# Rounding a sigmoid to 16 bits: one GpSimd operation with a minimum, or two additions with the minimum in VectorE's product

### What does this kernel compute?

```python
def act_qdq(x):
    qmax = 2.0 ** 15 - 1.0
    scale = jnp.maximum(jnp.max(jnp.abs(x)) / qmax, 1e-12)
    return jnp.clip(jnp.round(x / scale), -qmax - 1.0, qmax) * scale

def fixed_qdq_u16(x):
    scale = 1.0 / 65536.0
    return jnp.clip(jnp.round(x / scale), 0.0, 65535.0) * scale

x = act_qdq(x)
up = act_qdq(x @ lpbq_dequant(w_up).T)
gate = act_qdq(x @ lpbq_dequant(w_gate).T)
sig = fixed_qdq_u16(jax.nn.sigmoid(gate))
gate = act_qdq(gate * sig)
o = act_qdq(gate * up)
return o @ lpbq_dequant(w_down).T
```

### Which lines change?

GpSimd adds 192 and takes it off again, in two operations with a wait between them, and no longer takes the minimum; VectorE's product takes the minimum of the sigmoid with 65535/65536, in the place where it subtracted 192.

```diff
             def sixteen(cc, f):
 
-                pool.wait_ge(sig_ready, cc * KF + f + 1)
+                u = cc * KF + f
+                pool.wait_ge(sig_ready, u + 1)
                 sg = sig[:, f % 3, :]
                 apart(pool)
-                pool.tensor_scalar(sg, sg, 65535.0 / 65536.0, ROUND16, ALU.min, ALU.add).then_inc(n_ready, 1)
+                pool.tensor_scalar(sg, sg, ROUND16, 1.0, ALU.add, ALU.mult).then_inc(pool_step, 1)
+                pool.wait_ge(pool_step, u + 1)
+                apart(pool)
+                pool.tensor_scalar(sg, sg, -ROUND16, 1.0, ALU.add, ALU.mult).then_inc(n_ready, 1)
...
             def gated(cc, f, u):
                 dve.wait_ge(n_ready, u + 1)
-                dve.scalar_tensor_tensor(out=unit(G, f, cc), in0=sig[:, f % 3, :], scalar=ROUND16, in1=gq[f],
-                                         op0=ALU.subtract, op1=ALU.mult).then_inc(g2_ready, 1)
+                dve.scalar_tensor_tensor(out=unit(G, f, cc), in0=sig[:, f % 3, :], scalar=65535.0 / 65536.0, in1=gq[f],
+                                         op0=ALU.min, op1=ALU.mult).then_inc(g2_ready, 1)
```

### Where does the old version spend its time?

The page is one execution under the profiler, slowest core; times in us unless marked ns, Lnnn a source line. Parts: engine busy times, 40 slices in busy tenths (PEclk is TensorE's granted clock), DMA queues, the critical chain, the costliest instruction groups (busy, mean ns, idle before and its releaser), DMA issues.

```text
span 845.8 us, 16256 instructions
## 1 busy us (share of the span) xinstructions
PE 637.5 (75%) x5592; PEld 486.1 (57%) x5593; DVE 538.9 (64%) x1171; ACT 413.1 (49%) x645; POOL 195.9 (23%) x205
## 2 busy tenths in 40 slices
PE   4258777895799960089668998898998795369996
PEld 4246656674444420078556676676776573269995
DVE  8648767557633899945356677777676663535553
ACT  8336848463544996434146455555554542012221
POOL 2063838300000993000000100101101000035663
PEclk9669999998799985589888999999999996569999
DMA  8810000000000000000660000000000032023330
GB/s 220 235 22 3 2 2 3 2 2 1 1 0 0 0 0 0 0 1 0 243 204 1 14 14 2 12 12 0 0 0 25 1 125 76 25 63 99 103 96 27
DMA packets 28661, 34.58 MB, mean 41 GB/s; under 512 B 6130, under 2 KB 23796, under 8 KB 28484
## 3 DMA queue, kind: packets, MB, share of 16 engines
q1 hardware_dynamic: 25668, 25.79, 10.2%
q0 software_dynamic: 2944, 8.13, 3.1%
HBM read 25.72 MB, written 7.47 MB: 39 GB/s over the span
## 4 chain that ended last, share of the span: by engine, by line
PE 51%; DVE 24%; issue 7%; ACT 6%; POOL 6%; SPq 4%; DMA 1%; DVEq 1%; ACTq 0%; POOLq 0%
PE PS L1955 6%; PE PS L2197 5%; PE PS L1990 5%; PE PS L2207 5%; DVE negm L1566 4%; PE PS L2029 4%; PE PS L2111 3%; PE PS L2097 2%; PE PS L2085 2%; PE PS L2059 2%; PE PS L2099 2%; DVE arena L1383 2%; PE PS L1832 2%; PE PS L2044 1%; DVE neg L1227 1%
## 5 line engine op out<-in xcount | busy, mean ns | idle before, releaser
L1566 DVE TENSOR_REDUCE negm<-PS 128x2 f32<-128x512 f32 x128 | 86.6, 685 | 13.6 <-PE PS L2085 13.3
L1955 PE MATMUL PS<-zT,wspace 128*128 (+1 forms) x192 | 84.8, 604 | 2.8 <-DVE zT L1364 2.8
L637 POOL TENSOR_SCALAR sig<-sig 128x512 f32<-128x512 f32 x24 | 47.6, 1984 | 119.9 <-ACT sig L933 118.1
L1023 ACT ACTIVATE pt_more<-PS 128x512 f32<-128x512 f32 x64 | 38.1, 597 | 59.8 <-PE PS L2099 58.9
L2097 PE MATMUL PS<-arena 96*128 96x256 bf16 x256 | 64.8, 279 | 2.6 <-ACT sig L1023 1.8
L1955 PEld LDWEIGHTS PS<-zT,wspace 128*128 128x128 f32 x192 | 37.1, 194 | 49.2 <-issue 40.4
L2099 PE MATMUL PS<-sig,select_row 96*128 96x256 bf16 x256 | 64.5, 278 | 0.0
L843 ACT ACTIVATE sig<-PS 128x512 f32<-128x512 f32 x64 | 38.4, 600 | 44.5 <-PE PS L1884 44.5
L2085 PE MATMUL PS<-arena 96*128 96x256 bf16 x256 | 49.8, 278 | 10.6 <-DVE negm L1566 8.5
L1227 DVE TENSOR_REDUCE neg<-PS 128x4 f32<-128x512 f32 x64 | 43.8, 684 | 21.4 <-PE PS L1852 21.2
L1832 PE MATMUL PS<-identb,wspace 128*96 128x128 bf16 x352 | 27.8, 237 | 36.2 <-POOL wspace L618 13.6
(11 more groups left out here) (297 smaller groups left out, 1634.4 us busy)
## 6 DMA issues: line engine op xcount, KB each, us to landing
arena<-in_L_ffn_W_dram SPq DMA_DIRECT2D x2, 4096.0 KB, 20.9
zT<-in_ctx_dram SPq DMA_DIRECT2D x4, 512.0 KB, 9.5
X<-in_x_dram SPq DMA_DIRECT2D x4, 512.0 KB, 10.2
rows_zx<-X SPq DMA_DIRECT2D x4, 512.0 KB, 3.7
rows_zx<-zT SPq DMA_DIRECT2D x4, 512.0 KB, 3.0
arena<-work SPq DMA_DIRECT2D x4, 400.0 KB
sig<-in_ctx_dram SPq DMA_DIRECT2D x4, 256.0 KB, 2.7
work<-in_ctx_dram SPq DMA_DIRECT2D x4, 256.0 KB, 2.7
```

The source lines that it names most:

```text
L637: pool.tensor_scalar(sg, sg, 65535.0 / 65536.0, ROUND16, ALU.min, ALU.add).then_inc(n_ready, 1)
L1566: dve.tensor_reduce(negm[:, :, h], s_bank[h % 2], AX.X, ALU.max, negate=True).then_inc(max_done, 1)
L1955: ins = pe.matmul(PS[:, f, :], wT[:, k, P * f:P * f + P], zT[:, k, ds(cc * CH, CH)], start=(k == 0), stop=(k == KD - 1))
```

### How long did it take before?

| what | value |
|---|---|
| median of 3 runs | 853.57 us (851.24 to 854.62) |
| the profiled execution, its own time | 847.58 us |
| its span in the profile | 845.8 us |
| granted TensorE clock, mean | 0.891 |
| PE busy | 637.5 us (75%) |
| DVE (VectorE) busy | 538.9 us (64%) |
| ACT (ScalarE) busy | 413.1 us (49%) |
| POOL (GpSimd) busy | 195.9 us (23%) |
| chain that ended last, by engine | PE 51%, DVE 24%, issue 7%, ACT 6%, POOL 6% |

### What was expected?

The prediction took GpSimd's rounding to pace the 2.00 us period, with VectorE pacing after the change. Savings of 2.3 + 1.8 us and a little from GpSimd's later end, about 4.3 us, gave 849.3 us, range 846.0 to 853.0.

### What happened to the run time?

The edit saved 0.66% of the run time.

The changed kernel takes 846.26 us (median of 7 runs, 841.7 to 849.65) against 851.24 us for the kernel before (7 runs, 848.36 to 854.62). The ratio is 0.9934, with a 95% interval of 0.9907 to 0.9961: faster by 0.66%, which on 851.24 us is 5.6 us, between 3.3 and 7.9 us. The two medians differ by 4.98 us, inside that interval.

What follows compares the result with a forecast made beforehand.

Steps and rivals of the forecast that it cites:

- That GpSimd set the pace: In the loop's 2.00 us period, GpSimd's rounding of 1946 ns ends the chain of waits, so its gains reach the end.
- That two additions take about 1.5 us: On GpSimd, two additions of about 0.66 us each, a wait of some 0.1 us and the usual gap make about 1.5 us.
- the minimum is what is slow: In GpSimd's old minimum-and-addition, the minimum seems slow, as an addition times one over 128x576 takes only 739 ns.
- The first four units: Products at the stage's start, 2.50 us apart before, come about 1.9 us apart, so four units save about 2.3 us.
- What was to come on top from the end of the stage: A little saving from the later end of GpSimd, added to 2.3 + 1.8 to reach about 4.3 us.
- I take half.: In the loop, a period of 1.80 us would save 3.6 us over some 18 units; the prediction counts 1.8 us.
- The forecast's way to a slower kernel: Short GpSimd operations and product delay each other: product 1.2 us, period 2.3 us, 860 us; slower by over 0.5%: chance 0.08.

### Why was the prediction right in its direction and short in its size?

**The main cause.** In the kernel before, GpSimd's rounding of the sigmoid set a pace of 2.00 us per unit of 128x512 in the loop, 1.92 us of work and a gap of 0.08 us. The change replaces its one long operation by two short ones, 0.62 and 0.86 us, so VectorE, with the gating product and two maxima, and ScalarE set the pace at 1.80 us. The stage shrank from 53.76 to 47.63 us, by 6.13 us; the whole kernel became faster by 0.66% (interval 0.39 to 0.93%). Three runs show it from three sides: with GpSimd's operation alone replaced by one addition times one, the stage took 47.51 us and the kernel 0.77% less; with VectorE's half alone, 53.74 us; with the old slow operation shortened to 448 of 512 columns, 48.85 us, at a period of 1.79 us.

**That GpSimd set the pace** was right, and the run with 448 columns is what shows it, since VectorE was without idle time in the loop before as well, but for 0.76 us ahead of its first product.

**That two additions take about 1.5 us** was near enough: 0.62 + 0.15 + 0.86 = 1.63 us, of which 0.24 us is the second one's wait for VectorE's product. It rested on a row of the same form elsewhere in the kernel, an addition times one over 576 columns in 739 ns. The reason given, that the minimum is what is slow, was too narrow, and the forecast of a fast operation did not depend on it. Minimum then addition, addition then minimum and minimum then multiplication take 1.92 us (2.16 us in one of them, which also meets a product), and so do two additions in one operation. The fast form is the pair of addition and multiplication.

**The first four units, forecast to save 2.3 us at 1.9 us apart,** saved 1.97 us: the products came 2.02, 1.96 and 2.25 us apart. The forecast took 2.50 us before from the rows without saying why it was not 2.00: GpSimd's operation was itself stretched to 2.43 us there by the product. What was to come on top from the end of the stage, 0.2 us in the sum, was 0.60 us.

**The step that failed: "I take half."** The prediction saw that the product took 0.89 us in the loop and 0.69 us in the first units, did not know how much of the 0.20 us would go, and counted 1.8 of 3.6 us. All of it went: the period fell from 2.01 to 1.80 us, which saved 3.56 us over 17 periods. The trace before pointed to it. An engine that is paced by another should show idle time; VectorE showed none in the steady loop, so slack could only sit inside an instruction, and the only one that had grown, by just the 0.20 us between 2.00 and 1.80, was the product, the one that meets GpSimd's operation. That it would not be held up anew by the short operations was not to be read there, and the changed kernel shows it: the product takes 0.69 us. With this term at 3.6 us the forecast saving of 4.3 us would have been 6.1 us; the stage saved 6.13 us. That this sum then agrees so well is partly luck, since the first units gave 0.3 us less and the end 0.4 us more than their terms.

The whole time alone could not show this miss, as 4.3 us lies within the measured 3.3 to 7.9 us; the stage does. The base was also high: the median of 3 runs was 853.57 us, that of 7 runs 851.24. Of the 3.0 us between the forecast of 849.3 us and the measured 846.26 us, 2.3 us are the base.

**The forecast's way to a slower kernel,** that fast GpSimd operations and the product hold each other up until the product takes 1.2 us, is half true. They do: GpSimd's second addition takes 0.86 us instead of 0.62, and one product, the third, took 1.14 us. But in the loop GpSimd has 0.17 us of idle time left in each unit even so, and the product stays at 0.69 us, as it starts 0.47 us after the first addition and 0.31 us before the second (302.38 us, beside 301.91 and 302.69).

### What carries over to other kernels?

When two engines both look full in the same period, compare each group's length with its length where it runs undisturbed. An engine that has a stretched instruction and no idle time may still be the follower; here shortening the other engine's work gave the whole stretch back. Look at the first units by themselves too, where the two engines can meet in the other order. On GpSimd look up the price of the exact pair of operations in the trace before counting instructions, since two operations of a fast pair can be shorter than one of a slow pair. Moving the odd operation, the minimum, into a step that VectorE does anyway was free here, where it took the place of a subtraction.

### What did the runs show of the hardware?

**The pair of operations sets GpSimd's price.** Over 128x512 f32 in place, `add, mult` took 0.62 us when undisturbed; `min, add`, `min, mult`, `add, min` and `add, add` took 1.92 us, three times as much. The Trainium skill, "GPSIMD Engine Reference", section "Engine selection", calls GpSimd roughly line-rate for operations with one input; these runs show two rates for such operations. The `min, add` form over 448 columns took 1.705 us (median) against 1.920 us over 512, so as an estimate about 3.4 ns a column and 0.2 us fixed.

**GpSimd's operation and a two-input VectorE product hold each other up: the one that begins second waits until about half a microsecond after the start of the first.** Where the product began first, GpSimd's operation ended late. The changed kernel, timeline:

```profile
302.69 0.86 POOL L641 TENSOR_SCALAR sig<-sig 128x512 f32<-128x512 f32 x1 [0.15 <-POOL sig L638]
...
302.38 0.69 DVE L1387 SCALAR_TENSOR_TENSOR arena<-sig,work 128x512 f32 x1
```

It ends at 303.55 us, which is 302.38 + 0.55 + 0.62; with one GpSimd addition instead of two, where both began at 306.74 us, it took 0.54 + 0.62 us. The slow operation does the same in the first units of the kernel before: 279.43 + 0.55 + 1.92 = 281.90 us, as measured (279.47 + 2.43). Where GpSimd began first, the product ended late, by the same rule. The kernel before:

```profile
318.46 1.92 POOL L637 TENSOR_SCALAR sig<-sig 128x512 f32<-128x512 f32 x1
```

Its product of 318.73 us ends at 319.62 us, which is 318.46 + 0.49 + 0.67. With two additions in one operation it is 309.82 + 0.49 + 0.67 = 310.98 us, as measured (310.20 + 0.78). With GpSimd's operation over 448 columns the product began 0.48 us after it, and was not stretched at all. The maxima between them, with one input, stayed at about 0.67 us in every kernel.

The Trainium skill, "SBUF — State Buffer", section "Who interferes with whom", says that a VectorE instruction with two SBUF inputs contends with a GpSimd instruction that reads SBUF; the traces agree. The Trainium skill, "SBUF — State Buffer", section "SBUF: two separate sides", says that whichever of the two starts first has the shared port pair for the whole instruction. The operations of 0.62 us can be read that way, since 0.49 us is most of their length; those of 1.92 us cannot: the product ran wholly inside a GpSimd operation of 1.92 us, from 0.49 us after its start, without making it longer. That the slow form reads its input early and then computes would explain it, but no run here separates reading from computing.

This wait is booked inside the instruction's length and not as idle time: in the loop before, the product took 0.89 us and not 0.69 us with no idle time ahead of it.
